# A field-interaction tower on one core: one-piece products in tile 0, one-hot lookups for three tiles, right factors copied from the left ones, and a rearranged start and end

## What was changed

The one-hot lookups cover the small tables of tiles 0, 1 and 2 (57 instead of 27), which leaves 99 gathers; their comparison moves from VectorE to two ScalarE operations, and 7 of the 21 groups run in between the passes of tile 0. `staggered`, `spun` and `cycle` are gone: the fields are copied once, as three equal copies (`tripled`, split between VectorE and ScalarE), and turned into `left`; each right factor is laid together from three row windows of `left` by three DMAs (two in the passes that use 78 rows), and those of the first two passes come from TensorE, by permutation matrices. In tile 0 the product is not split: TensorE takes it whole, one float32 product for each bank. The copies for the next tile stand at pass 7, 6 and 8 of the tile before. TensorE does transposes that nobody reads during the start. The last tile's end uses more PSUM banks and shares its work between ScalarE and VectorE.

```diff
-FRONT = BLOCK - 1
-CYCLE = 126
-RIGHT_ROWS = CYCLE - FRONT
+TWISTED = 2
...
-PICKS = 27
+SMALL_TABLES = 19
+PICKED_TILES = 3
+PICK_GROUPS = -(-SMALL_TABLES // PER_BANK)
...
+EARLY_GROUPS = 7
+EARLY_ADDED = 5
+LEAD_GROUPS = PICK_GROUPS + EARLY_GROUPS
+PICK_TICKS = 2
+PICKS_FROM, BLOCKS_AT = 1, 3
+IDLE_TURNS, LEFT_IDLE_TURNS = 6, 10
+COPY_D = 10
...
-PREPARE_AT = 12
-FILL = 2.3
+PREPARE_AT = {1: 7, 2: 6, 3: 8}
+SPLIT_AT = 10
+FILL, FIRST_FILL = 2.3, 0.8
...
+def whole(t):
+    return t == 0
...
 def prepare_items(t):
-    return ([(0.1, 0, [("wrap", t, 0, 0), ("wrap", t, 1, 0)])]
-            + [(1.6, 0, [(kind, t, g, 0)]) for kind in ("left", "cycle") for g in range(DIM // WIDE_D)])
+    return ([(0.0, 1, [("wrap", t, part, 0)]) for part in range(2)]
+            + [(2.0, 0, [("left", t, g, 0) for g in range(DIM // WIDE_D)])])
...
+def early_steps():
+    groups = range(PICK_GROUPS, LEAD_GROUPS)
+    steps = [("lanes", groups[0], 0, 0)]
+    for i in groups:
+        steps += [("lanes", i + 1, 0, 0)] * (i + 1 < LEAD_GROUPS) + [("pick", i, 0, 0)]
+    adds = [[("mask", i, 0, 0), ("add", i, 0, 0)] for i in groups]
+    wraps = [("wrap", 0, part, 0) for part in range(2)]
+    steps += wraps[:1] + sum(adds[:EARLY_ADDED], []) + [("idle", 0, 0, 0)] + wraps[1:] + sum(adds[EARLY_ADDED:], [])
+    steps += [("left", 0, g, 0) for g in range(2)] + [("idle", 0, 1, 0)] + [("keep", 0, g, 0) for g in range(2)]
+    return steps + [("fold", 0, 0, 0)] + [("twist", 0, i, 0) for i in range(TWISTED)] + [("highs", 0, 0, 0)]
...
+def last_steps():
+    t, q = TILES - 1, QUADS - 1
+    steps = [("turn", t, q - 1, 0), ("last_turn", t, q, 0), ("gram", t, q - 1, 0)]
+    steps += [("last_dense", t, i, 0) for i in range(H1 - 1)] + [("gram", t, q, 0)]
+    steps += [("sum", t, m, 0) for m in range(0, FIELDS, SUM_GROUP)]
+    steps += [("last_z1", t, i, 0) for i in range(H1 - 1)] + [("last_dense", t, H1 - 1, 0), ("last_z1", t, H1 - 1, 0)]
+    steps += [("last_z2", t, i, 0) for i in range(H1)] + [("last_hidden", t, j, 0) for j in range(H1)]
+    return steps + [("last_y", t, 0, 0)]
...
+        if now and not whole(now[0]):
             steps.append(("round",) + now)
         if con:
             steps.append(("contract",) + con + (1,))
-        if rem:
+        if rem and not whole(rem[0]):
             steps.append(("remainder",) + rem)
+        steps += spreads
+        spreads = [("spread" if s[0] == "fields" else "keep",) + s[1:] for s in fillers if s[0] in ("fields", "left")]
+        steps += pick_steps(at - PICKS_FROM)
+        if at == BLOCKS_AT:
+            steps.append(("blocks", 0, 0, 0))
+        if at == SPLIT_AT:
+            steps.append(("split", 0, 0, 0))
...
-        spun = sb("spun", [TILE, CYCLE, DIM])
-        staggered = sb("staggered", [TILE, ROWS, DIM])
+        tripled = sb("tripled", [TILE, DIM, ROWS])
+        twist_sb = sb("twist_sb", [FIELDS, TWISTED, ROWS])
         left = [sb(f"left{i}", [ROWS, HALVES * WIDE]) for i in range(2)]
-        cycle = sb("cycle", [CYCLE, HALVES * WIDE])
-        right = [sb(f"right{i}", [RIGHT_ROWS, WIDE]) for i in range(RING)]
+        right = [sb(f"right{i}", [ROWS, WIDE]) for i in range(RING)]
...
+        def tripled_part(t, fs, ds):
+            from_emb = emb[t % 2][:, :, :].rearrange("b f d -> b d f")[:, ds, fs]
+            to = tripled[:, :, :].rearrange("b d (c f) -> b d c f", c=BLOCKS)[:, ds, :, fs]
+            return to, from_emb.unsqueeze(2).to_broadcast([TILE, ds.stop - ds.start, BLOCKS, fs.stop - fs.start])
...
-                wait_wide(sp, wide_out, "cycle", t)
+                wait_left(sp, wide_out, t)
                 for s in range(HALVES):
-                    for i in range(1, PASSES):
+                    for i in range(PASSES):
                         n = ring_number(t, s, i)
+                        if n < 0:
+                            continue
                         if n >= RING:
-                            sp.wait_ge(products_ready, number(*ring_user(n - RING)) + 1)
-                        first = FRONT - ORDER[i]
-                        sp.dma_start(right[n % RING][:, :],
-                                     cycle[first:first + RIGHT_ROWS, half(s)]).then_inc(right_in[n % RING], 16)
-            sp.wait_ge(tops_out, TILES * TOP_FILLS)
+                            sp.wait_ge(products_ready, n - RING + TWISTED + 1)
+                        for j in range(pass_blocks(i)):
+                            first = FIELDS - BLOCK * j - ORDER[i]
+                            sp.dma_start(right[n % RING][j * FIELDS:(j + 1) * FIELDS, :],
+                                         left[t % 2][first:first + FIELDS, half(s)]).then_inc(right_in[n % RING], 16)
+            sp.wait_ge(tops_out, (TILES - 1) * TOP_FILLS)
+            sp.wait_ge(last_y_out, 1)
...
             def multiply_pairs(s):
                 _, t, h, i = s
                 n, rows = number(*s[1:]), pass_rows(i)
                 if n >= PRODS:
-                    dve.wait_ge(lo_ready, n - PRODS + 1)
-                if i == 0:
-                    wait_wide(dve, wide_out, "left", t)
-                    wait_wide(dve, wide_out, "cycle", t)
-                    factor = cycle[rows, half(h)]
+                    if whole(number_tile(n - PRODS)):
+                        dve.wait_ge(contracted, 2 * (n - PRODS + 1))
+                    else:
+                        dve.wait_ge(lo_ready, split_number(n - PRODS) + 1)
+                if n < TWISTED:
+                    dve.wait_ge(twisted, n + 1)
+                    factor = wides[n][rows, :]
                 else:
                     r = ring_number(t, h, i)
-                    dve.wait_ge(right_in[r % RING], 16 * ring_fills(r))
+                    dve.wait_ge(right_in[r % RING], ring_in(r))
                     factor = right[r % RING][rows, :]
+                if i == 0:
+                    wait_left(dve, wide_out, t)
                 nc.vector.tensor_tensor(prod[n % PRODS][rows, :], left[t % 2][rows, half(h)], factor, ALU.mult).then_inc(products_ready, 1)
...
-            def keep_cycle(s):
+            def keep_left(s):
                 _, t, g, _ = s
-                dve.wait_ge(wide_full[g], wide_fill[g][s] + 1)
-                if t >= 1:
-                    last = ring_number(t - 1, HALVES - 1, PASSES - 1)
-                    for r in range(last - RING + 1, last + 1):
-                        dve.wait_ge(right_in[r % RING], 16 * ring_fills(r))
-                nc.vector.tensor_copy(wide_columns(cycle[:, :], g), by_sample(wides[g][0:CYCLE, :])).then_inc(wide_out[g], 1)
+                dve.wait_ge(wide_full[g], wide_fill[g]["left", t, g, 0] + 1)
+                if t >= 2:
+                    dve.wait_ge(turn_full, turn_fill["fields", t - 2, QUADS - 1, 0] + 1)
+                nc.vector.tensor_copy(wide_columns(left[t % 2][:, :], g), by_sample(wides[g][0:ROWS, :])).then_inc(wide_out[g], 1)
...
+            def compare_lanes(i):
+                g = groups[i]
+                n = (g.stop - g.start) * TILE
+                act.wait_ge(lanes_full, i + 1)
+                if i >= 2:
+                    act.wait_ge(one_hot_ready, i - 1)
+                apart = apart_sb[i % 2][:, 0:n]
+                nc.scalar.activation(apart, lane_bank(i)[:, 0:n], ACT.Abs, bias=lane_block_sb[:, 0:1]).then_inc(apart_ready, 1)
+                act.wait_ge(apart_ready, i + 1)
+                if i >= PICK_GROUPS + 2:
+                    act.wait_ge(picks_full, i - 1)
+                nc.scalar.activation(one_hot(i).rearrange("v f b -> v (f b)"), apart, ACT.Relu, bias=1.0,
+                                     scale=-1.0).then_inc(one_hot_ready, 1)
...
+            def turn_idly(s):
+                if s[2] == 1:
+                    for at in range(LEFT_IDLE_TURNS):
+                        transpose(turn_bank[:, at % QUAD * TILE:(at % QUAD + 1) * TILE], eye_sb[:, :], eye_sb[:, :])
...
-            def fill_cycle(s):
-                _, t, g, _ = s
-                pe.wait_ge(spun_ready, SPUN * (t + 1))
-                wait_bank(wide_out[g], wide_fill[g][s])
-                for at in range(WIDE_D):
-                    last = transpose(wides[g][0:CYCLE, at * TILE:(at + 1) * TILE], spun[:, :, g * WIDE_D + at], eye_sb[:, :])
-                last.then_inc(wide_full[g], 1)
+            def twist_fields(s):
+                i = s[2]
+                pe.wait_ge(twists_in, 16)
+                wait_left(pe, wide_out, 0)
+                rows = pass_rows(i)
+                for part in range(2):
+                    cols = slice(part * BANK, (part + 1) * BANK)
+                    last = mm(wides[i][rows, cols], twist_sb[:, i, rows], left[0][0:FIELDS, cols], start=True, stop=True)
+                last.then_inc(twisted, 1)
...
+                if part == 0 and whole(t):
+                    pe.wait_ge(pair_w_ready, 1)
+                    pe.wait_ge(products_ready, n + 1)
+                elif part == 0:
                     pe.wait_ge(pair_lo_ready, 1)
```

(114 more changed lines are left out.)

335 lines of the change are left out of this document (211 added, 124 removed).

## The computation

```python
# 39 tables; 512 samples; rows of 16 floats. e: [512, 39, 16]
e = jnp.stack([tbl_0[ids[:, 0]], ..., tbl_38[ids[:, 38]]], axis=1)
# _cin(e, [W0, W1]), two layers:
X0 = Xi = e
for W in (W0, W1):                      # W0: [39*39, 128], W1: [39*128, 128]
    z = jnp.einsum('bmd,bnd->bdmn', X0, Xi).reshape(B, D, M0 * mi)
    Xi = jnp.einsum('bdp,po->bod', z, W)
    res.append(Xi)
z = jnp.sum(jnp.concatenate(res, axis=1), axis=-1)   # [512, 256]
h = jnp.concatenate([z, dense_ctx], axis=1)          # [512, 272]
h = jnp.maximum(h @ W_top1 + b_top1, 0.0)            # 512 wide
h = jnp.maximum(h @ W_top2 + b_top2, 0.0)            # 256 wide
y = h @ W_top3
```

## Baseline

| | |
|---|---|
| median of 3 executions | 310.24 us (307.39 to 316.03) |
| profiled execution: its own time | 307.53 us |
| profiled execution: span | 305.2 us |
| granted TensorE clock, mean over the span | 0.883 |
| busy: TensorE / VectorE / ScalarE / GpSimd | 223.8 / 175.6 / 124.0 / 169.4 us |
| chain that ended last, by engine | GpSimd 55%, TensorE 25%, issue 14% |

### One profiled run, no edit

How to read it: one execution, slowest core, us unless ns; L and a number is a source line. 1 busy time by engine, 2 the same in 40 slices (tenths; PEclk the granted TensorE clock), 3 DMA queues, 4 the chain that set the end, 5 groups by cost and what they waited for, 6 DMA issues and landing times.

```text
span 305.2 us, 4450 instructions
## 1 busy us (share of the span) xinstructions
PE 223.8 (73%) x1673; PEld 184.5 (60%) x1673; DVE 175.6 (58%) x199; ACT 124.0 (41%) x219; POOL 169.4 (56%) x133
## 2 busy tenths in 40 slices
PE   2952708787086699996568999880978999996894
PEld 2732706555083579775546698760846897774893
DVE  3799349997029897344189783461397955551000
ACT  1002414467133581465235634571246614754102
POOL 4777778898778789787788888785000000000000
PEclk9995665999559999999598999995779999999599
DMA  6995069990006998010049991000089940000000
GB/s 169 266 283 175 9 148 220 219 203 8 6 6 150 232 227 186 5 9 5 6 90 236 222 220 32 9 5 6 0 197 230 228 123 2 0 2 1 2 0 0
DMA packets 17014, 31.59 MB, mean 104 GB/s; under 512 B 4286, under 2 KB 9473, under 8 KB 16994
## 3 DMA queue, kind: packets, MB, share of 16 engines
q1 hardware_dynamic: 12866, 30.25, 40.5%
q0 software_dynamic: 4128, 1.07, 3.8%
HBM read 7.71 MB, written 0.00 MB: 25 GB/s over the span
## 4 chain that ended last, share of the span: by engine, by line
POOL 55%; PE 25%; issue 14%; ACT 2%; DMA 1%; DVE 1%; POOLq 0%; ACTq 0%; DVEq 0%
POOL emb L362 55%; PE sums L672 9%; PE top_bank L718 7%; PE wides L705 2%; PE top_bank L738 1%; PE turn_bank L681 1%; PE wides L649 1%; DVE blocks L508 1%; PE turn_bank L689 1%; DMA emb<-tbl,ids_sb 1%; DMA ids_sb<-ids 1%; PE top_bank L728 1%; PE top_bank L730 1%; PE top_bank L729 1%; ACT h L604 1%
## 5 line engine op out<-in xcount | busy, mean ns | idle before, releaser
L362 POOL DMA_INDIRECT emb<-tbl,ids_sb x129 | 169.2, 1311 | 41.8 <-issue 39.0
L488 DVE TENSOR_TENSOR prod_lo<-prod,prod_hi 117x1024 fp32r<-117x1024 f32 (+1 forms) x56 | 68.3, 1219 | 18.1 <-ACT prod_hi L565 18.1
L565 ACT CAST prod_hi<-prod 117x1024 fp32r<-117x1024 f32 (+1 forms) x56 | 58.9, 1052 | 43.8 <-DVE prod L481 32.2
L672 PE MATMUL sums<-prod_hi,pair_hi 117*128 117x512 f32 (+1 forms) x112 | 51.6, 461 | 21.0 <-DVE prod_lo L488 20.9
L481 DVE TENSOR_TENSOR prod<-left,right 117x1024 f32<-117x1024 f32 x48 | 58.7, 1222 | 5.9 <-DMA right<-cycle 5.9
L672 PE MATMUL sums<-prod_hi,pair_lo 117*128 117x512 f32 (+1 forms) x112 | 46.5, 415 | 0.0
L672 PE MATMUL sums<-prod_lo,pair_hi 117*128 117x512 f32 (+1 forms) x112 | 46.3, 413 | 0.0
L672 PEld LDWEIGHTS sums<-prod_hi,pair_hi 117*128 117x128 f32 (+1 forms) x112 | 22.3, 199 | 32.0 <-issue 26.7
L718 PEld LDWEIGHTS top_bank<-gram,w_sb 128*128 128x128 f32 x312 | 39.1, 203 | 3.8 <-issue 2.9
L718 PE MATMUL top_bank<-gram,w_sb 128*128 128x128 f32 x312 | 39.8, 288 | 1.6 <-ACT gram L592 1.6
L649 PE MATMUL wides<-eye_sb,staggered 128*117 128x128 f32 x64 | 15.0, 427 | 32.0 <-ACT staggered L543 32.0
(11 more groups left out here) (56 smaller groups left out, 199.6 us busy)
## 6 DMA issues: line engine op xcount, KB each, us to landing
right<-cycle SPq DMA_DIRECT2D x48, 480.0 KB, 9.1
emb<-tbl,ids_sb POOLq DMA_INDIRECT x129, 2.6
gram<-small SPq DMA_DIRECT2D x6, 240.0 KB, 3.8
wt<-W_top SPq DMA_DIRECT2D x1, 768.0 KB, 15.1
wt<-W_top SPq DMA_DIRECT2D x1, 512.0 KB, 6.8
x<-W_pairs SPq DMA_DIRECT2D x1, 351.0 KB
x<-W_mirror SPq DMA_DIRECT2D x1, 351.0 KB
dense_sb<-dense_t SPq DMA_DIRECT2D x1, 256.0 KB, 5.9
```

The source lines that it names most:

```text
L362: nc.gpsimd.indirect_dma_start(emb[t % 2][:, f, :], None, tables[f], bass.IndirectOffsetOnAxis(ap=ids_sb[:, t, f:f + 1], axis=0)).then_inc ...
L488: nc.vector.tensor_tensor(prod_lo[n % LOS][rows, :], prod[n % PRODS][rows, :], prod_hi[n % HIS][rows, :].bitcast(F32), ALU.subtract).then_ ...
L565: copy(prod_hi[n % HIS][rows, :], prod[n % PRODS][rows, :]).then_inc(hi_ready, 1)
L672: last = mm(sums[:, cols], weights[rows, k, :], moving, start=(i == 0 and at == 0), stop=(i == PASSES - 1 and at == len(terms) - 1))
```

## On the chip

The kernel now needs 19.8% less time.

| | before | after |
|---|---|---|
| median | 310.31 us (307.39 to 316.03, 4 executions) | 248.44 us (246.8 to 249.88, 4 executions) |
| profiled span | 305.2 us | 248.1 us |
| mean granted TensorE clock | 0.883 | 0.972 |
| busy TensorE / VectorE / GpSimd | 223.8 / 175.6 / 169.4 us | 226.0 / 167.4 / 123.6 us |

The ratio is 0.8025, with a 95% interval from 0.7957 to 0.8094: about 62 us less. The forecast was 268 us with a range from 254 to 284, so the direction was right and the kernel came out faster than the range allows.

What follows compares the result with a forecast made beforehand. GpSimd's gathers were taken to bound the kernel through tile 3's start. Last gather at 168 us, six passes to 190, tile 3 to 240 and an end of 26 gave span 266, time 268 us, range 254 to 284.

Steps and rivals of the forecast that it cites:

- The start and tile 0: Start of the kernel: tile 0's first product stays near 40 us and tile 0 ends near 80 us.
- the last gather at 168 us: GpSimd's chain: 30 gathers fewer save 49 us off about 212, giving 163; slower gathers beside denser VectorE make it 168.
- the whole products in tile 0: Tile 0: unsplit products relieve VectorE there only, each pass's 480 KB need 2.1 us; little was counted for them.
- six passes of 3.6 us behind the wait: Tile 2: waits at pass 8 until 168 us for tile 3's gathers, then six passes of about 3.6 us reach 190.
- Tile 1 at 50 us: Tile 1: runs at TensorE's pace for 50 us and ends near 130 us.
- Tile 3 and the end: Last tile: tile 3 runs from 190 to 240 us, then the end takes 26, about 4 saved by banks and shared work.
- The forecast of the other side: Right factors, three short DMAs a pass at half rate: 4.2 to 4.5 us a pass, about 315 us; chance of slower 0.03.

## Afterwards

### Why the prediction was right in direction and too high

**The main cause, and what the sum had of it.** Two limits had to come down together, and the change brings both down. The first is the chain of gathers on GpSimd: with 30 of 129 replaced by lookups on TensorE, and tile 0's products left whole, the last one ends at 156.5 us instead of 211.4. With 118 gathers instead of 99, and nothing else altered, the changed kernel takes 277.25 us (one execution) instead of 248.4. The second limit is the kernel's own pace: with 118 gathers in the old arrangement no copy waits for a gather any more, and the time is still 297.6 us (one execution), while the changed kernel takes 245.2 us with 80. A large part of that second difference is the preparation of the next tile (copy, turn, `left`) well inside the running one: moved to the border between the tiles, and nothing else altered, it makes the changed kernel take 277.4 us instead of 248.4. The old arrangement with 118 gathers shows the same kind of hole, 12.8 to 14.0 us at each border without a new product. These numbers don't add up, as each limit hides the other: with the preparation between the tiles 19 gathers are worth 4.1 us, and in the kernel before 11 gathers fewer brought 11 us.

**The start and tile 0: right.** The forecast had the first product near 40 us and the end of tile 0 near 80. They came at 37.6 and 78.9 us.

**The step that failed first: the last gather at 168 us.** The forecast took 49 us for 30 gathers off 212, which gives 163, and added 5 because a denser VectorE would slow the others down. Of the whole products in tile 0 it said that they count little. The gathers ended at 156.5 us (the copies behind them went on at 157.9), and one took 1.58 us with its gap where the forecast had 1.64: they got faster, not slower. With tile 0's products split again the last gather ends at 175.9 us, beyond the forecast, and the time is 259.4 us (one execution that compares), 11 us more. Of these 19 us at the last gather, 9 arise in tile 0; the rest come from three gathers of 7.12, 4.63 and 9.20 us in tile 1, where both kernels split, and why VectorE had no pause just there stays open.

That TensorE works less is not the reason: a whole pass takes it 2.0 us (66.62 to 68.60 us in the trace), a split one 1.7 (76.69 to 78.36 us in the trace with split products), both at a granted clock of 0.99 to 1.00. For the gathers the reason is the form of VectorE's operations. Most gathers take GpSimd 0.94 us, and single ones up to 9.2 us while VectorE goes from one operation with two SBUF inputs to the next. Tile 0 was given 14 needless VectorE operations of 1.2 us, in one kernel with two SBUF inputs each and in another with one. In 20.7 us of full VectorE 8 gathers passed in the first and 15 in the second, and the last gather came at 168.8 and at 159.7 us, against 156.5 without them. By time the two are less far apart: 254.6 us (one execution that compares) and 252.2. So the whole products bring time in two ways, which were not told apart by size: VectorE has less to do (the second kernel, whose gathers in tile 0 are not held up, is still 3.8 us slower than the changed one), and the gathers of tile 0 run undisturbed. The term that failed was a count of gathers times their mean price over the whole kernel, plus a slowdown: the mean depends on VectorE's gaps, and tile 0 got those gaps back.

The Trainium skill, in "GPSIMD Engine Reference", section "1. Specifications", says that GpSimd's SBUF interfaces are shared with VectorE, with contention where VectorE's instruction has two SBUF inputs or runs in a two-port mode. The gathers beside the needless operations with two SBUF inputs (8 in 20.7 us), against those beside the ones with one (15), agree with the first half of this. Copies of fields, with one SBUF input, didn't let a gather through either (one of 7.68 us passed over such a copy), and whether they run in such a mode no run here shows.

**The step that failed second: six passes of 3.6 us behind the wait.** The forecast let tile 2 stop at pass 8 and run six passes at TensorE's pace, 22 us. The trace shows four products between the wait and tile 3's first, in 11.6 us. The second copy of the fields stands a pass behind the first, and the pipeline had run on to its tenth product. During these four passes VectorE, not TensorE, set the pace: it was busy for 11.60 of 11.60 us, 2.9 us a pass.

**Tile 1 at 50 us: mis-sized, without consequence.** It took 42.3 us. The 50 us are what the kernel's last tile takes, which also has to finish its own pipeline; tile 1 hands that over to the next. As the gathers set when tile 2 could go on, this doesn't stand in the total.

**Tile 3 and the end: right within 3 us.** Tile 3 took 50.0 us (forecast 50), though the forecast read its length in the kernel before as 52 us from the product at 221.03 us, which is tile 2's last; tile 3's first is at 223.29, and it took 49.7. The end took 28.6 us (forecast 26). The saving was right, 3.7 us where about 4 were forecast, but it was taken off 29 to 31 us, and the end before was 32.3. The summing products alone still take 10.6 us there (11.5 before).

The terms close the account: 266 us of span forecast, less 10.1 (168 to 157.9), less 10.4 (22 to 11.6), plus 2.6 for the end, is 248.1, the span measured. Beside the sum, the forecast took the kernel before to be bound by gathers alone up to tile 3's start, which is half of it: without any wait for gathers it still takes 297.6 us. Its sum for the changed kernel was spared this fault, since it put no hole between the tiles, but it named no reason for that, and early preparation, worth 29 us, stands in it only as something that waits for gathers.

**The forecast of the other side** was that right factors in three short transfers a pass would come at half the rate. In the slices of the page inside tiles 0 and 1 the transfers ran at 165 to 194 GB/s, where slices full of them had 219 to 236 before, and VectorE waited for them for 3.9 us in all.

**What stays open.** Of the 20 us between the two arrangements with 118 gathers, and of the 29 us for staging, a part may be TensorE's clock: the mean granted clock is 0.972 in the changed kernel, 0.913 with preparation between the tiles, 0.883 before. The needless transposes during the start, and the single `left` instead of `left` and `cycle`, were not taken out alone.

### What to carry to other kernels

Before a chain of waits is priced, ask what the kernel would take without it. Here two limits of about the same height lay on each other: gathers held 49% of the changed kernel's chain, and 19 of its 99 gathers were worth 3 us. Preparation for the next tile that needs several engines one after the other (copy, turn, copy, transfer: 14.6 us without a product) belongs well inside the running tile; that needs a second buffer for what the running tile still reads, as `left` has. Where GpSimd issues gathers, look not at VectorE's busy time but at how long it goes from one operation with two SBUF inputs to the next: a kernel may win by giving TensorE a costlier form of its product if this takes such operations off VectorE.

### What the runs showed of the hardware

- A gather of 128 rows takes GpSimd 0.94 us at the least, with 0.30 us in between, and stretched to 9.20 us beside an unbroken row of VectorE operations that read two SBUF tensors, with two copies from SBUF to SBUF among them. In 20.7 us of full VectorE, 8 gathers passed where both of a pass's operations read two SBUF tensors, and 15 where every second one read one (a sum).
- A float32 product as a whole takes TensorE 2.0 us for a pass of two banks, and three split ones for the same pass 1.7 us, so the whole form is slower there, though it is one product for each bank instead of three.
- The share of the chain is no measure of a gain: taking 19 gathers from 99 saved 3 us where gathers held 49% of it, and adding 19 to the same kernel cost 29 us.
